# A pre-norm decoder layer with routed experts: normalisation folded into the projections, ends and orders rebuilt

## The edit

- LayerNorm before the self-attention: x comes a second time from the host, already turned (`x_turned`), and is projected unnormalised. The rows of the three projection weights are centred (each less its own mean over the inputs), which makes the mean of x drop out. 1/std and the biases are applied on the way out of PSUM: q and k by one DVE instruction (`shift`) into `shifted`, v by the scale of the copy; the bias of v goes through the output weights into `out_bias`, which POOL adds to x.
- LayerNorm before the cross-attention and before the router logits: PE turns the raw x; Wq and Wr are centred, and 1/std scales q and the logits later. The rows sent to the experts are still normalised.
- PE loses the three bias matmuls and the two transposes of x of the self-attention. The low part of x of the self-attention is made by POOL (`split_x`).
- Start: the cross-attention weights come turned from the host; weights are prepared inside the pipeline's first windows, in order of need; x is loaded in chunks; biases and tables are issued by ACT; the empty rows are stored one share a window.
- End: the first expert's weights are loaded earlier and partly split in the first block, SP loads the first expert rows as soon as the scatters are done, and in the short last groups two batches are scattered in one window.
- All the order lists are new.

```diff
 PE_ORDER = order_of("""
-    c4.rows_b a1.project_v a2.weigh c4.turn_max_b c3.project_v c4.columns_b a2.turn_back a1.rows_a c4.weigh
-    a2.turn_o a1.turn_max_a c4.turn_back a2.project_out c4.turn_o a1.columns_a c3.rows_a a0.turn_x r5.turn
-    c4.project_out c3.turn_max_a r5.logits a1.rows_b c3.columns_a c2.turn_x r6.rank a0.project_qk
-    a1.turn_max_b c2.project_qk a1.columns_b
+    c5.turn_back a1.project_qk a2.turn_max_a a3.project_out c5.turn_o a2.columns_a c4.rows_a r6.turn
+    c5.project_out c4.turn_max_a a2.rows_b c4.columns_a r6.logits c3.turn_x a1.project_v a2.turn_max_b r7.rank
+    c4.rows_b a2.columns_b c3.project_qk c4.turn_max_b a2.weigh c4.columns_b c3.project_v a2.turn_back
+    c4.weigh a1.rows_a a2.turn_o
 """)
 POOL_ORDER = order_of("""
-    r6.gap a0.norm r5.norm c2.split_ctx c2.norm r7.scatter r6.gates c2.rotate
+    c3.rotate a1.add_bias a0.split_x c2.split_ctx a0.norm r7.scatter r5.norm r6.gates c2.norm r5.gap
 """)
+def scattered_in(i):
+    g = GROUP_OF[i]
+    k = i - GROUP_END[g] - 1 + GROUPS[g]
+    return GROUP_END[g] + (k if GROUPS[g] == GROUPS[0] else k // 2)
...
             def turn_x():
-                after(e, v["xn"], b)
+                after(e, ev["a"]["x_out"], b)
...
-                    m = e.transpose(wk[0][:, j * P:(j + 1) * P], t["xn"][:, j * P:(j + 1) * P], ident[:])
+                    m = e.transpose(wk[0][:, j * P:(j + 1) * P], xb(b)[:, j * P:(j + 1) * P], ident[:])
...
-                if bias:
-                    m = e.matmul(dst, ones_r[:], bias2[:, i0:i0 + n, :].rearrange("p a d -> p (a d)"),
-                                 start=False, stop=True)
...
-                if s == "a":
-                    m = e.matmul(dst, ones_r[:], bias2[:, 3, :], start=False, stop=True)
...
-            def norm_apply():
-                reuse(e, v["xT_ps"], b)
-                ln_dve_apply(e, t, v, b, t["xn"][:])
+            def shift():
+                after(e, v["qk_ps"], b)
+                after(e, v["rstd"], b)
+                reuse(e, v["qk_lo"], b)
+                e.scalar_tensor_tensor(shifted[:].rearrange("p n d -> p (n d)"), wk[1], rstd(t, b),
+                                       qk_bias[:].rearrange("p n d -> p (n d)"), ALU.mult, ALU.add).then_inc(v["shifted"], 1)
...
+            def split_x():
+                after(e, v["xT_hi"], b)
+                e.tensor_tensor(t["xT_lo"][:, 0].rearrange("p j q -> p (j q)"), x_now[:, b % 2],
+                                t["xT_hi"][:, 0].bitcast(F32).rearrange("p j q -> p (j q)"),
+                                ALU.subtract).then_inc(v["xT_lo"], 1)
+
+            def add_bias():
...
+                e.tensor_tensor(xb(b), xb(b), out_bias[:], ALU.add).then_inc(v["biased"], 1)
...
         @block.sync
         def _(sp):
...
-            sp.dma_start(x_all[:, 1:, :], x[1:].rearrange("b s d -> s b d")).then_inc(s_rest, 16)
-            sp.wait_ge(s_zeros, 1)
-            for i in range(EXPERTS):
-                sp.dma_start(xg[i * CAP:(i + 1) * CAP, :].rearrange("(p r) d -> p (r d)", p=P),
-                             empty[:].rearrange("p r d -> p (r d)")).then_inc(s_zero, 16)
...
-            sp.wait_ge(s_wT, 8)
-            load_first(sp)
-            sp.wait_ge(s_kept, 16 * BATCH)
+            load_x(sp, 1)
+            turns(sp, SP_ORDER, sp_layer, None)
+            for g, m in enumerate(GROUPS):
+                sp.wait_ge(s_scat[g], m * TOPK * 16)
+            load_rows(sp)
...
+            ahead = {("a", "split_x", 0): [lambda: center(0)], ("a", "split_qk", 0): [lambda: center(1), lambda: high(0), lambda: high(1)],
+                     ("a", "split_x", 1): [last_weights], ("a", "split_v", 0): [last_weights],
+                     ("a", "turned_o", 0): [cross_high], ("c", "split_qk", 22): [lambda: load_weights(e)],
+                     ("r", "turned", 30): [lambda: act_first(e, s_kept)]}
+            for i in range(2, len(X_CHUNKS)):
+                ahead["a", "split_qk", 4 * i - 7] = [lambda i=i: load_x(e, i)]
+            for i in range(EXPERTS):
+                ahead["a", "split_v", 2 + i] = [lambda i=i: zero_rows(e, i)]
```

More of the change, by code:

```diff
@@ L157, in load_first, with load_rows @@
             sp.dma_start(b2_t[:], b2.rearrange("(a e) d -> a e d", a=1).broadcast_to([P, EXPERTS, DIM])).then_inc(s_b2, 16)
[L159 to L165, removed]
+        def load_rows(sp):
+            for h in range(2):
+                start = h * (CAP // 2)
+                sp.dma_start(expert_rows[h][:], xg[start:start + CAP // 2, :].rearrange("(t p) d -> p t d", p=P)).then_inc(s_rows[h], 16)
@@ new lines, in act_first, with act_second @@
+        def act_first(a, s_kept):
+            a.wait_ge(loaded[0], 16)
+            a.wait_ge(s_kept[0], 16 * 8)
+            a.activation(flat[0], w1_raw.rearrange("p j n -> p (j n)"), ACT.Copy).then_inc(split[0], 1)
+        def act_second(a, s_kept, s_b1T, b1_turned):
+            a.wait_ge(loaded[1], 16)
+            a.wait_ge(s_kept[2], 16 * 8)
+            a.activation(flat[2], w2_raw.rearrange("p m n -> p (m n)"), ACT.Copy).then_inc(split[2], 1)
+            a.wait_ge(s_b1T, 1)
+            a.activation(b1_t[:], b1_turned, ACT.Copy).then_inc(s_b1t, 1)
@@ new lines, in dve_first, with pe_first @@
+        def dve_first(d, s_kept):
+            d.wait_ge(split[0], 1)
+            d.wait_ge(s_kept[1], 16 * 8)
+            d.tensor_tensor(flat[1], w1_raw.rearrange("p j n -> p (j n)"), flat[0].bitcast(F32), ALU.subtract).then_inc(split[1], 1)
+        def pe_first(pe, bank, s_b1T):
+            pe.wait_ge(loaded[2], 16)
+            n = EXPERTS * HIDDEN // P
+            pe.transpose(bank[:, 0:n], b1_rows[:], ident[0:n, 0:n]).then_inc(s_b1T, 1)
+        attention(nc, x, x_turned, ctx, (wq, wk, wv, wp), (bq, bk, bv, bp), (Wq, Wk, Wv, Wo), Wr, br, rope_cos, rope_sin,
+                  xg, out, x_all, ident, w_raw, s_scat, expert_rows, load_weights, load_rows, act_first, act_second, dve_first, pe_first)
@@ L167, in attention @@
+        experts(nc, W1, W2, w1_raw, w2_raw, (w1_hi, w1_lo, w2_hi, w2_lo), b1_t, b2_t, expert_rows, loaded, s_rows, split, s_b1t,
+                xg, out, ident)
+def attention(nc, x, x_turned, ctx, w_self, b_self, w_cross, Wr, br, rope_cos, rope_sin, xg, out, x_all, ident,
+              w_raw_all, s_scat, expert_rows, load_weights, load_rows, act_first, act_second, dve_first, pe_first):
     with ExitStack() as es:
@@ L423, in project_out @@
                 for j in range(KT):
-                    m = e.matmul(dst, t["oT"][:, j, :], w_out[s][:, j, :], start=j == 0, stop=s == "c" and j == KT - 1)
-                if s == "a":
-                    m = e.matmul(dst, ones_r[:], bias2[:, 3, :], start=False, stop=True)
+                    m = e.matmul(dst, t["oT"][:, j, :], w_out[s][:, j, :], start=j == 0, stop=j == KT - 1)
                 m.then_inc(v["y_ps"], 1)
@@ L441, in turn @@
             def turn():
-                after(e, rv["xn"], b)
+                after(e, ev["c"]["x_out"], b)
                 after(e, ev["c"]["oT"], min(b + LOGITS_LAG, BATCH - 1))
@@ L734, in gap @@
                 e.wait_ge(rv["which"], GROUP_END[g] + 1)
+                after(e, rv["xn"], GROUP_END[g])
                 ch.carry()
@@ L748, in scatter @@
                 after(e, rv["sidx"], GROUP_OF[b])
+                after(e, rv["xn"], b)
                 ch.wait()
@@ L779, in turns @@
                     for b in instances(stage, t - lag):
+                        for work in ahead.get((s, stage, b), ()):
+                            work()
                         if stage in GROUPED:
@@ L785, in attention, with load_x, zero_rows @@
         block = es.enter_context(nc.Block())
+        def load_x(sp, i):
+            lo, hi = X_CHUNKS[i]
+            if i > 1:
+                sp.wait_ge(s_x[i % 2], 16 * (i // 2))
+            sp.dma_start(x_all[:, lo:hi, :], x[lo:hi].rearrange("b s d -> s b d")).then_inc(s_x[i % 2], 16)
+        def zero_rows(sp, i):
+            if i == 0:
+                sp.wait_ge(s_zeros, 1)
+            sp.dma_start(xg[i * CAP:(i + 1) * CAP, :].rearrange("(p r) d -> p (r d)", p=P),
+                         empty[:].rearrange("p r d -> p (r d)")).then_inc(s_zero, 16)
@@ L809, in _ @@
+            load_rows(sp)
+            for k in s_kept:
+                sp.wait_ge(k, 16 * 8)
         @block.gpsimd
@@ L819, in _ @@
-            e.memset(before[:], 1.0)
-            e.memset(low_row[:], -1.0)
-            ch.link(e.iota(iota8_int[:], pattern=[[1, EXPERTS]], base=0, channel_multiplier=0))
-            for m in (ident, identb):
-                e.affine_select(out=m[:], in_=m[:], compare_op=ALU.not_equal, fill=1.0, base=0,
-                                pattern=[[-1, P]], channel_multiplier=1)
-            e.affine_select(out=before[:], in_=before[:], compare_op=ALU.is_gt, fill=0.0, base=0,
-                            pattern=[[1, P]], channel_multiplier=-1)
@@ new lines, in constants @@
+            def constants():
+                e.memset(identb[:], 0.0)
```

(109 more changed lines are left out.)

345 lines of the change are left out of this document (185 added, 160 removed).

## The computation

```python
def layernorm(x):
    return (x - mean(x)) / sqrt(var(x) + 1e-5)          # no gain, no offset

def self_attention(x):                                   # w* = fake_quant(w*)
    q, k, v = x @ wq.T + bq, x @ wk.T + bk, x @ wv.T + bv
    return merge(softmax(q @ k.T * 0.25) @ v) @ wp.T + bp

def cross_attention(query, ctx):
    q, k, v = rope(query @ Wq.T), rope(ctx @ Wk.T), ctx @ Wv.T
    return merge(softmax(q @ k.T * 0.25) @ v) @ Wo.T

def ffn(x):                                              # top 2 of 8, at most 1024 tokens an expert
    gates = softmax(top2(x @ Wr + br))
    return sum over chosen e of gate_e * (gelu(x @ W1[e] + b1[e]) @ W2[e] + b2[e])

x = x + self_attention(layernorm(x))
x = x + cross_attention(layernorm(x), ctx)
x = x + ffn(layernorm(x))
```

## The kernel as it stood

| | before |
|---|---|
| time, median of 3 runs | 1078.07 us (1077.76 to 1081.34) |
| profiled execution, its span | 1077.96 us, 1075.0 us |
| PE, PEld busy in the span | 930.8 us (87%), 776.6 us (72%) |
| DVE, ACT, POOL busy | 707.0 us (66%), 484.2 us (45%), 430.5 us (40%) |
| DVE of one normalise or split, 128 x 256 (150 to 500 us) | 0.41 to 0.43 us |
| DVE `rope<-c_banks,cos_t`, 128 x 512 from PSUM | 0.68 us |
| POOL `c_xT_lo<-ctx_now,c_xT_hi`, 128 x 256 | 0.73 us |
| DVE, POOL busy from 300 to 500 us | 166.0 us, 79.7 us |
| granted clock, 20 to 60 us | 0.57 of full speed |
| granted clock, 100 to 580 us and 600 to 660 us | 1.00; 0.50 to 0.59 |

### Profiler output for the unedited kernel

The page is one execution under the profiler, slowest core; times in us unless marked ns, Lnnn a source line. Parts: engine busy times, 40 slices in busy tenths (PEclk is TensorE's granted clock), DMA queues, the critical chain, the costliest instruction groups (busy, mean ns, idle before and its releaser), DMA issues. The chain is left out here.

```text
span 1075.0 us, 25548 instructions
## 1 busy us (share of the span) xinstructions
PE 930.8 (87%) x9797; PEld 776.6 (72%) x9797; DVE 707.0 (66%) x1878; ACT 484.2 (45%) x835; POOL 430.5 (40%) x598
## 2 busy tenths in 40 slices
PE   2379899998999899999998642999999999999996
PEld 2256777777777677777776421888888889898886
DVE  7247788887888778888887521656555555546553
ACT  2134555555555555656555211443434433334342
POOL 4011213233335334434433552427354454545372
PEclk8589999999999999999999755999999999999999
DMA  9723525444354444535444511316060605244232
GB/s 312 284 56 60 89 56 95 76 80 99 91 105 94 87 95 95 103 78 104 89 84 73 172 46 48 111 28 157 1 157 5 152 10 147 39 117 104 53 36 24
DMA packets 182067, 99.72 MB, mean 93 GB/s; under 512 B 137587, under 2 KB 176824, under 8 KB 180817
## 3 DMA queue, kind: packets, MB, share of 16 engines
q1 hardware_dynamic: 160464, 75.30, 29.7%
q0 software_dynamic: 12288, 14.69, 7.8%
q10 hardware_dynamic: 9216, 8.39, 2.4%
HBM read 37.41 MB, written 29.62 MB: 62 GB/s over the span
## 5 line engine op out<-in xcount | busy, mean ns | idle before, releaser
L1027 PE MATMUL o_bank<-w_hi,g_hi 128*128 128x256 f32 x512 | 150.6, 294 | 11.3 <-DVE g_lo L1135 11.3
L1055 ACT ACTIVATE act_out<-h_bank,b_now 128x512 f32<-128x512 f32 x128 | 87.3, 689 | 151.9 <-PE h_bank L1010 135.2
L1027 PE MATMUL o_bank<-w_hi,g_lo 128*128 128x256 f32 x512 | 146.3, 286 | 0.0
L1027 PE MATMUL o_bank<-w_lo,g_hi 128*128 128x256 f32 x512 | 146.2, 286 | 0.0
L1096 POOL TENSOR_TENSOR w_lo<-w_raw,w_hi 128x2048 fp32r<-128x2048 f32 x15 | 69.1, 4607 | 142.5 <-ACT w_hi L1068 79.5
L1133 DVE CAST g_hi<-act_out 128x512 fp32r<-128x512 f32 x128 | 87.2, 681 | 49.7 <-ACT act_out L1055 49.5
L1107 POOL DMA_INDIRECT out<-yw,token x64 | 104.7, 1636 | 16.3 <-issue 16.1
L1027 PEld LDWEIGHTS o_bank<-w_hi,g_hi 128*128 128x128 f32 x512 | 98.6, 193 | 16.3 <-DVE g_lo L1135 16.2
L1158 DVE TENSOR_TENSOR y<-o_bank,b_t 128x256 f32<-128x256 f32 x64 | 27.2, 425 | 118.2 <-PE o_bank L1027 118.0
L1010 PE MATMUL h_bank<-xT_hi,w_hi 128*128 128x512 f32 x256 | 101.9, 398 | 2.6 <-issue 2.6
L718 POOL TENSOR_TENSOR rot<-rope 128x512 f32<-128x512 f32 x32 | 40.7, 1272 | 152.7 <-DVE rope L587 152.7
(11 more groups left out here) (206 smaller groups left out, 2350.5 us busy)
## 6 DMA issues: line engine op xcount, KB each, us to landing
w_raw<-in_L_ffn_W SPq DMA_DIRECT2D x16, 1024.0 KB, 8.1
expert_rows<-r_xn SPq DMA_DIRECT2D x8, 1040.0 KB, 17.5
rows<-expert_rows SPq DMA_DIRECT2D x16, 520.0 KB, 4.3
ctx_now<-in_ctx ACTq DMA_DIRECT2D x32, 128.0 KB, 2.7
out<-x_all ACTq DMA_DIRECT2D x32, 128.0 KB, 1.7
x_all<-in_x SPq DMA_DIRECT2D x1, 3968.0 KB, 16.1
expert_rows<-r_xn,r_sidx POOLq DMA_INDIRECT x64, 2.5
b_t<-in_L_ffn_b SPq DMA_DIRECT2D x1, 1024.0 KB, 10.7
```

Source lines behind the costliest of these rows:

```text
L1027: mm = pe.matmul(o_bank[r % 2][:, 0:DIM], l[:, m, r * P:(r + 1) * P], w[:, m, :], start=k == 0, stop=k == 3 * MT - 1)
L1055: a.activation(act_out[m % 2][:], h_bank[m % 4][:], ACT.Gelu, bias=b1_now[:, m:m + 1]).then_inc(gelu_s, 1)
```

## Measured

The kernel now needs 3.1% more time.

The changed kernel took 1111.51 us (median of 4 runs, 1109.53 to 1116.37) against 1078.48 us before: a ratio of 1.0308, interval 1.0266 to 1.0349. It is slower by 33 us. The profiled execution took 1116.37 us, its span is 1114.6 us; the span before was 1075.0 us.

The account below looks back on a forecast made before the run. The prediction took PE to bound the middle and summed gains of 24 us there, 21 at the start and 8 at the end: 1078 - 53 = 1025 us, 8 times in 10 between 1003 and 1049.

Parts of the forecast that it names:

- PE is the bound of the middle, and stays it, so what PE sheds counts in full: Middle: PE, busy 187.9 of 200 us, remains the bound, so its saving counts fully, 24 us over 32 batches.
- PE loses 0.75 us a window: Middle: dropped bias matmuls (0.35 and 0.12 us) and a pair of transposes (0.27 us) save about 0.75 us a window.
- the 24 us of the middle: Middle: about 0.75 us of PE work saved a window, over 32 batches, makes 24 us.
- First scores near 22 us, a net gain of 21 us at the start: Start: first scores move from 46.8 to near 22 us; less some 4 us of delay, net gain 21 us.
- a delay of 4 us in the first windows: Start: cross weights and the fold delay the first windows by some 4 us.
- The end gives 8 us: End: two scatters a window and earlier row loads save 8 of the 16 us before the first expert matmul.
- the three estimates: The gains forecast for the middle, start and end: 24, 21 and 8 us.
- The stated way to a slower kernel: Each window: POOL's split and rotation wait behind scatters, 2 us more over 32 windows, about 1085 us; slower overall had chance 0.04.

## Afterwards

### Why the prediction was wrong

**The main cause.** The kernel became slower because its new ScalarE list issues the context load, the store of the residual and the new load of the turned x, 128 KB each, at the moment at which the cross-attention's DMA transpose of q and k is issued. The transpose then landed after a median of 5.3 us against 4.5 us before, and TensorE waited for it for 35.8 us in 21 of 24 windows instead of 3.9 us in 6 of 26. The latest landings, 5.8 to 7.8 us, are those of the six windows in which the first of the three left between 0.2 us ahead of the transpose and 0.1 us behind it. With those three transfers alone moved to the end of ScalarE's window, the kernel took 1068.05 us instead of 1111.51 us, against 1078 us before. The change is worth about 1% as it stands without that placement; the placement cost 4%. A smaller part, about 7 us, is the load of the first expert's weights (3.1 MB) in the middle of the attention: a transpose among these transfers landed after 11.5 us, and with the three transfers moved the two windows around that load still took 20.2 and 21.5 us instead of 17. With this load put behind the attention and other added traffic taken out, the 29 windows took 6.6 us less; the load was not moved alone.

The Trainium skill, in DMA: Bandwidth & Descriptors, section "Issuing engines are not separate DMA queues", says that transfers started by the scalar, sync or gpsimd engine all run on the same 16 DMA engines and interleave. The traces agree: SyncE's transpose landed in 4.2 us (median of the landings recorded) with ScalarE's three transfers moved away and in 5.3 us with them beside it.

**How a late landing costs more than its wait.** Measured from 100 to 550 us and divided by the length of a window, TensorE is busy 15.9 and idle 1.1 us a window before, and busy 16.2 and idle 2.5 us after. One more version has the three transfers moved and the change's other traffic taken out of the middle: no turned x from the third batch on (its self-attention projects an older x), x in one piece, the expert's weights behind the attention. There it is 15.5 and 1.5 us. Of the 1.75 us between the last two, 1.05 us are idleness; the other 0.7 us are the same instructions busy for longer, which fits the lower clock. Behind a wait of 3.9 us the granted clock was 0.50 (1.2 GHz), and neighbouring matmuls of 128x256 started 0.21 us apart instead of 0.12 us at 2.4 GHz. In seven of 24 windows a wait for the transpose was followed by such a stretch; these seven lasted 157 us together, 36 us more than seven windows of the kernel with the transfers moved. The Trainium skill, in TensorE: Matmul & The Clock Gate, section "HAM oscillation — how this bites in real kernels", describes this: a wait on a DMA throttles TensorE again, and the next piece of work starts cold. The trace agrees for this wait of 3.9 us.

Point by point:

- *PE is the bound of the middle, and stays it, so what PE sheds counts in full* (the step that failed; it was priced at 24 us). It rested on PE's busy share, 187.9 us of 200. But each window also has chains between engines with a DMA transpose in them, and the new lists moved TensorE's waits onto these: 29 windows went from 493.6 to 543.5 us, a loss of 49.9 us in place of the gain. The prediction put the added load of x and the new places of the other transfers at nothing, without a reason: it did not ask which transfer is in flight beside the transpose on which TensorE waits next. That 128 KB more a window is harmless at another moment was measured: in the kernel before, issued about 1.5 us ahead of the transpose, they changed nothing (ratio 1.0011).
- *PE loses 0.75 us a window.* Without the added traffic its busy time fell by 0.4 us, from 15.9 to 15.5, about half of that (no run shows where the other half went); and its idle time rose from 1.1 to 1.5 us, so the window stayed at 17.0 us. In that version TensorE waits 0.8 us in every window for the self-attention's transpose, which is issued 4.6 us after ScalarE's half of the split instead of 0.8 us. That this wait is what used up the saving is read from the traces and was not tested. So even with no late landing the 24 us of the middle don't come: their price rested on busy time alone.
- *First scores near 22 us, a net gain of 21 us at the start.* They began at 39.3 us instead of 46.8 us. Their transpose was issued at 28.3 us and landed 4.3 us later; the scores stood behind the preparation of the value and output weights and the matmuls that sum the means and the bias of v, which end at 39.3 us on TensorE's own list. By the first transpose of the cross-attention only 3.6 us were left. The fold (centring the weights, taking in the bias of v) was priced, with the cross-attention's weights, as a delay of 4 us in the first windows; it stands ahead of the first scores.
- *The end gives 8 us.* From the last scatter to the first expert matmul it went from 16.2 to 12.6 us. From the last marked transpose to that matmul 4.7 us were gained, and 1.9 us in the experts: together 6.6 us, the best of the three estimates. But loading the expert's weights early, which is part of this saving, went with about 7 us lost in the middle, so the end gave little on balance.
- *The stated way to a slower kernel: POOL's split and rotation behind the scatters become the last wait.* The size was nearer the truth (1.7 us more a window, against 2 us in that sentence), but that is luck, as the mechanism was another. TensorE waits for the transposes, and its wait falls from 35.8 to 14.0 us when only ScalarE's transfers move; POOL itself stood idle ahead of its rotation for 144.6 us in 24 windows, until DVE had made its input.

### What to carry to other kernels

When a pipeline hands data on by a short DMA that an engine is about to need, treat the moment of every other transfer as part of the schedule: list what is issued within a microsecond of it, and put bulk loads and stores where none is in flight. A busy share of 94% doesn't mean that work taken from that engine shortens the loop; look at which wait closes a window, and how many microseconds lie between a landing and its use. A large load that is moved to an earlier place needs the same look: as the traces have it, loading the expert's weights early lengthened the middle by about as much as the end gained. Behind a long wait of TensorE, look at the granted clock, and add the time at the lower clock to the wait. And moving work to give one wait slack can uncover another: with 1.3 us of work moved ahead of the scores the kernel became 31 us slower.

### What the runs showed of the hardware

- A DMA transpose of q and k (128x2048 f16) landed in 4.2 to 4.6 us (median) where no load or store was issued within 1 us of it, in 4.9 us with 256 KB issued up to 0.5 us ahead of it, and in 5.3 us with three transfers of 128 KB beside it. The longest grew faster: 7.8 us, where the first of the three left 0.2 us ahead of it and the scatters followed after 2.3 us, and 11.5 us with 3.1 MB issued 3.6 to 5.7 us ahead.
- In the changed kernel the granted clock read 0.50 to 0.72 over the 6 us behind seven waits for this transpose, of 2.0 to 4.2 us, and 1.00 behind all waits for it up to 1.6 us. The length of the wait alone doesn't decide it: with the three transfers moved, a wait of 2.9 us (ending at 436.8 us of the span) left the clock at 1.00.
